# Reordered loads between two stages of a routed block, and a third down chunk of the experts that counts all 128 rows

## The edit

In the passage, SyncE now loads the x1 rows of block 1 and the two halves of the last h2 block before the x1 rows of block 2, which used to come ahead of both. In the experts, GpSimd fills rows 96 to 127 of the third chunk of the down weights (two buffers) and of the gated values with zeros, between its stores of the shared MLP's rows. TensorE waits for the three fills once, before the first down product, and all nine matmuls of a down product read 128 rows.

```diff
             hold(s_tt, 2 * BT)
             load_x1(0)
-            hold(s_tt, 3 * BT)
-            load_x1(2)
             hold(s_x1, GT)
             load_x1(1)
             load_h2_halves(3)
+            hold(s_tt, 3 * BT)
+            load_x1(2)
             hold(s_tt, 3 * BT + 1)
             load_x1(3)
...
+            def zero_rows(b, part):
+                pool.wait_ge(s_u, NBLK - NB + b + 1)
+                pool.memset(part.bitcast(F32), 0.0).then_inc(s_zero, 1)
...
             store_block(0)
+            zero_rows(0, dn_w[CH[2]:P, 0, 2])
             store_block(1)
+            zero_rows(1, dn_w[CH[2]:P, 1, 2])
             load_g(1, range(CT))
             store_block(2)
             store_block(3)
+            zero_rows(2, a3_t[CH[2]:P, 2])
...
-                        mm = pe.matmul(ps[:, 2 + t % 4, :], a3_t[0:CH[c], c, a, t * P:(t + 1) * P],
-                                       dn_w[0:CH[c], e % 2, c, w, :], start=(a == LO and c == 0),
+                        mm = pe.matmul(ps[:, 2 + t % 4, :], a3_t[:, c, a, t * P:(t + 1) * P],
+                                       dn_w[:, e % 2, c, w, :], start=(a == LO and c == 0),
...
             def down_unit(e, t):
+                if isinstance(e, int) and (e, t) == (0, 0):
+                    pe.wait_ge(s_zero, 3)
```

More of the change, by code:

```diff
@@ L323, in routed_block_program @@
         s_put = sem("rows3_stored")
+        s_zero = sem("short_chunk_zeroed")
         block = ctx.enter_context(nc.Block(no_gpsimd_drain=True))
```

## What the kernel has to compute

```
x  = x + mlp_of_token_id(layernorm(x))              # 2048 tokens x 512, 4 weight sets ctx_2048[e]
h2 = layernorm(x)                                   # h2: 2048 x 512
logits = h2 @ router ; top 2 of 8 experts, weights by softmax
shared = (silu(h2 @ Wg) * (h2 @ Wu)) @ Wd           # inner size 1408 = 11 x 128
routed = for each expert: (silu(g @ wg) * (g @ wu)) @ wd   # 640 rows of h2, inner size 352 = 128 + 128 + 96
x  = x + shared + routed                            # all float32
```

## The kernel as it stood

| | |
|---|---|
| median of 3 runs | 784.27 us (783.53 to 785.34) |
| profiled execution | 784.23 us, span 782.5 us |
| TensorE busy | 764.6 us, 98% of the span |
| chain that ended last | PE 92%, DVE 3%, DMA 3% |
| up matmuls of the shared MLP, L1409 | 1032, mean 393 ns |
| down matmuls of the experts, L1535 | 360, mean 395 ns |

### Profiler output for the unedited kernel

How to read it: one execution, slowest core, us unless ns; L and a number is a source line. 1 busy time by engine, 2 the same in 40 slices (tenths; PEclk the granted TensorE clock), 3 DMA queues, 4 the chain that set the end, 5 groups by cost and what they waited for, 6 DMA issues and landing times.

```text
span 782.5 us, 12761 instructions
## 1 busy us (share of the span) xinstructions
PE 764.6 (98%) x3875; PEld 653.2 (83%) x3876; DVE 511.0 (65%) x930; ACT 227.7 (29%) x423; POOL 260.0 (33%) x341
## 2 busy tenths in 40 slices
PE   6899999989999999999999999999999999999997
PEld 5688888867788888888888888889999999999996
DVE  6788899964365777755454554786766666757632
ACT  4222333422121311112212122333443433433411
POOL 4655543300053000144433000075354343453432
PEclk9999999989999999999999999999999999999999
DMA  7362652590102101099998101257665755756422
GB/s 242 92 199 95 174 150 87 163 249 7 41 3 46 40 1 41 15 242 271 246 263 231 40 8 33 80 206 250 205 184 168 215 172 161 219 153 211 129 69 80
DMA packets 99185, 107.20 MB, mean 137 GB/s; under 512 B 20462, under 2 KB 76782, under 8 KB 99152
## 3 DMA queue, kind: packets, MB, share of 16 engines
q0 software_dynamic: 18896, 57.72, 23.4%
q1 hardware_dynamic: 80256, 49.07, 22.5%
HBM read 75.16 MB, written 35.28 MB: 141 GB/s over the span
## 4 chain that ended last, share of the span: by engine, by line
PE 92%; DVE 3%; DMA 3%; issue 1%; POOL 1%; ACT 1%; SPq 0%; DVEq 0%; POOLq 0%; ACTq 0%
PE ps L1409 29%; PE ps L1522 22%; PE ps L1440 15%; PE ps L1337 12%; PE ps L1535 10%; PE ps L1327 2%; DMA rows<-xh_rows 1%; PE ps L1451 1%; DMA acc<-in_ctx 1%; PE ps L1308 1%; DVE area_b L832 1%; DVE area_a L832 1%; DVE ps L940 1%; DMA acc<-in_x,get 0%; PE ps L1467 0%
## 5 line engine op out<-in xcount | busy, mean ns | idle before, releaser
L1409 PE MATMUL ps<-area_b,area_a 128*128 128x512 f32 x1032 | 244.3, 393 | 3.1 <-ACT area_b L644 3.1
L1409 PEld LDWEIGHTS ps<-area_b,area_a 128*128 128x128 f32 x1032 | 195.2, 190 | 44.9 <-ACT area_b L644 3.6
L1522 PE MATMUL ps<-area_a 128*128 (+5 forms) x1152 | 173.6, 308 | 0.0
L1522 PEld LDWEIGHTS ps<-area_a 128*128 128x128 f32 (+1 forms) x1152 | 168.2, 180 | 5.6
L1440 PE MATMUL ps<-area_a 128*128 128x512 f32 x528 | 127.0, 389 | 0.0
L1337 PE MATMUL ps<-area_a,area_b 128*128 x456 | 114.7, 400 | 3.1 <-ACT area_b L644 2.2
L1440 PEld LDWEIGHTS ps<-area_a 128*128 128x128 f32 x528 | 99.0, 188 | 21.0 <-DVE area_a L832 0.4
L1038 DVE TENSOR_TENSOR acc<-acc,ps 128x512 f32<-128x512 f32 x176 | 115.0, 683 | 0.0
L1070 DVE TENSOR_TENSOR gated<-gated,ps 128x512 f32<-128x512 f32 x44 | 30.2, 687 | 119.6 <-PE ps L1409 119.6
L1337 PEld LDWEIGHTS ps<-area_a,area_b 128*128 128x128 f32 x456 | 83.0, 188 | 21.0 <-issue 4.4
L1535 PE MATMUL ps<-area_b 128*128 (+2 forms) x360 | 88.8, 395 | 0.0
(11 more groups left out here) (162 smaller groups left out, 689.5 us busy)
## 6 DMA issues: line engine op xcount, KB each, us to landing
g_rows<-rows SPq DMA_DIRECT2D x160, 64.0 KB
rows<-g_rows POOLq DMA_DIRECT2D x40, 256.0 KB, 5.2
raw_u<-in_L_ffn_w_up_gate SPq DMA_DIRECT2D x32, 256.0 KB, 3.6
raw_u<-n_L_ffn_shared_w_up_gate SPq DMA_DIRECT2D x22, 256.0 KB, 3.4
acc<-in_ctx SPq DMA_DIRECT2D x4, 1024.0 KB, 9.3
acc<-xh_rows SPq DMA_DIRECT2D x4, 1024.0 KB, 5.4
raw_d<-in_L_ffn_w_down SPq DMA_DIRECT2D x16, 256.0 KB, 4.7
acc<-xh_rows SPq DMA_DIRECT2D x12, 256.0 KB, 4.9
```

The costliest lines, as they stand in the source:

```text
L1409: mm = pe.matmul(ps[:, g, :], weights[:, g, w, k, :], h2_t[:, b, m, k, :], start=(i == 0), stop=(i == 3 * KD - 1))
L1522: mm = pe.matmul(ps[0:m, g, 0:n], up_w[:, c, g, w, k, 0:m], g_t[:, e % 2, a, k, t0 * P:t1 * P], start=(i == 0), stop=(i == 3 * KD - 1))
```

## Measured

The kernel now needs 0.91% less time.

| | before | after |
|---|---|---|
| median | 783.9 us (783.39 to 785.34, 4 runs) | 776.5 us (776.17 to 778.83, 4 runs) |
| ratio, 95% interval | | 0.9909 [0.9885, 0.9933] |
| profiled execution, its span | 784.23 us, 782.5 us | 776.28 us, 774.5 us |
| mean granted TensorE clock in it | 0.995 | 1.000 |

The change takes 7.4 us off. The two spans differ by 8.0 us, and the timelines say where; their starts must be lined up first, since the execution after runs 0.8 us ahead from the first stage on, before anything that was changed (its first up matmuls of the shared MLP begin at 142.96, before at 143.75).

The account below looks back on a forecast made before the run. The prediction took TensorE to bound the kernel. It summed 5.4 us from the passage and 2.2 us from the experts to 7.6 us, from 784.3 to 776.7 us, with a range of 774.8 to 780.0 us.

Parts of the forecast that it names:

- The step that says why: Passage: x1 rows queued ahead of the last h2 block delay it; with the new order its tiles come 3 to 4 us earlier.
- The step that the block's issue could not move: Passage: the last h2 block's issues, beginning at 156.78, can hardly start earlier, since they wait for the last scattered rows.
- The term for the passage: TensorE's wait for the last h2 block and the low clock behind it: 5.97 us gained at most, about 5.4 likely.
- The clock as the reason of the second part: Behind the passage's wait, 24 matmuls take 8.43 us for 5.60 at granted clock 0.67, so 2.83 us more are lost.
- The forecast's reading of 0.67: Behind the passage's wait, the granted clock of 0.67 lies between the levels of 1.2 and 2.4 GHz.
- The term for the experts: Experts' 360 down matmuls: 7 ns each for going between 128 and 96 rows, 2.6 us, of which about 2.2 go.
- The strongest way to slower: Late fills, TensorE waiting some 3 us, low clock, h2 wait staying, no row-count gain: near 790 us; chance of slower 0.02.

## Afterwards

### Why the prediction was right, and where it was not

The forecast was 776.7 us against 784.3, and 776.5 against 783.9 was measured. The direction, the place and the total hold, but two of its terms were off, the passage 0.7 us too small and the experts 1.1 us too large. That they nearly cancelled is luck, and so is the 0.8 us by which the profiled execution after was ahead before anything that was changed.

The main cause of the measured outcome is the order of the loads. With the new order alone, and the experts' 96 rows as they were, the kernel took 777.86 us for 784.46 (ratio 0.9914, interval 0.9885 to 0.9944), 6.6 us less where the whole change gave 7.4. Not all of the 6.6 is in every execution: the fastest runs, which kept their clock, were 780.97 us before and 777.23 with the new order alone, 3.7 apart, which is the wait and little more; the rest goes with the low clock, which most runs before had, and with other chances of the single execution. The step that says why, that two megabytes of x1 rows queued ahead of the last h2 block delayed it and that it would come 3 to 4 us earlier without them, was right in kind and too cautious in size: the block's first tiles were turned 5.2 us earlier and its last split copy ended 4.4 us earlier, with about 1.1 us to spare. By how many one-megabyte loads were issued right ahead of it, the first tiles were turned 10.5 us after the block's first issue (two loads), 6.6 to 6.9 us (one) and at most 5.3 us (none). In the changed kernel one such load goes right behind the block, and the 5.3 us stand with it: a load in front costs, that one behind did not. The Trainium skill, page "DMA: Bandwidth & Descriptors", section "Queues, rings and completion order", says that on each DMA engine the descriptors of one issuing engine's ring are consumed in ring order; these three cases agree with that.

The step that the block's issue could not move, because it waits for the last scattered rows, was right: it came at 156.78 before and at 155.99 after, which is the 0.8 us by which that whole execution was ahead; after the change SyncE's queue waited 5.4 us there for those rows.

The term for the passage, 5.4 us likely and 5.97 at most, was mis-sized: the timelines give 6.12, of which 3.30 are the wait (3.14, and 0.16 by which a group overlaps the next when there is no wait) and 2.82 the matmuls behind it. The clock as the reason of the second part was right for most of it: eleven matmuls put into the wait, which left the block's first real matmul where it was, brought the 24 matmuls behind it from 8.43 to 5.79 us, and the granted clock was 0.999 or more in ten of ten runs, against 12 of 40 before. The forecast priced all 2.83 us to the clock. Of these 2.5 are its, 8.43 us less the 5.95 that the same matmuls took behind the same wait at a clock of 1.00; the other 0.35 stayed at that clock, and their cause is not shown. The forecast's reading of 0.67 as lying between the levels of 1.2 and 2.4 GHz fits: in slices of one microsecond the clock was 0.50 for the first five behind the wait and then, past one slice of 0.62, 1.00. It had fallen inside the wait, to 0.61 over the slice from 171 to 172, with TensorE idle since 169.18. The Trainium skill, page "TensorE: Matmul & The Clock Gate", section "Part 1: The HAM clock gate", says that in three measured kernels the gate passed four or eight of eight pulses and no number between; the slices agree, with 0.62 as one in which the level changed.

What the forecast left out is that this loss was not in every execution of the kernel before. In 28 of its 40 runs on two chips the mean granted clock was 0.998 or less, in 12 it was 0.999 or more, and their medians are 785.3 and 781.2 us. A mean does not say where the clock was lost; the one execution of that kernel that was traced lost it in this wait. With the 128 rows alone, one execution had the wait of 3.11 us and kept a clock of 1.00. One profile showed a cost that most runs seem to have, and the sum took it as certain. With the wait gone, no run of the new order lost the clock: it was 0.999 or more in all ten, four of the whole change and six with the order alone.

The term for the experts failed in size. The forecast read a distance of 7 ns between the experts' down matmuls and the shared ones as the price of going between 128 and 96 rows, and 2.2 us from it. Measured: 1.06 us, from 233.54 to 232.54 us between the first down product and the last group, and 0.06 us in that group. A kernel with the 128 rows and the old order of the loads has the same distances as the whole change, and one with the new order and 96 rows has those of before, so it is the row count. With the first matmul's 0.39 us taken off, eighteen in a row went from 0.233 to 0.228 us each, near the 0.226 of the shared MLP, but nine alone between up matmuls only from 0.234 to 0.231. So more than half of the gap in the single nines has another reason. That it lies in going from up to down matmuls and back was not tried.

The strongest way to slower, late fills that hold up TensorE and an x1 load that holds up the last scattered rows, did not come: the three fills took 0.95 to 1.21 us each, the last ended 3.6 us ahead of the first down product, and the last scattered rows were not held up by the earlier x1 load.

### What to carry to other kernels

When TensorE waits for a load, look at what the same queue was given just before it: bulk that is not needed for another 10 us can go behind a load that is needed at once, or be issued while the producer of that load is still working. A wait can cost more than its length, so look at the granted clock of the stretch behind it, in more than one execution. And a rate that differs between two stages is not yet the price of the one difference that one has in mind: here it was worth about half, 1.06 us of a forecast 2.2.

### What the runs showed of the hardware that was not expected

The low clock behind the wait is a matter of the execution: the same wait of 3.1 us ended in 8.43 us for 24 matmuls in one and in 5.95 in another, and the kernel before had a mean clock of 0.998 or less in 28 of 40 runs. A shorter wait can end in it too: behind one of 2.15 us in the first expert, at the end of which TensorE began again at 550.49, the clock was 1.00 at first and 0.50 from 552 to 555 us, in an execution of the kernel that had only the x1 rows of block 1 moved.

The first stage has a late start of its own, in three of the eight profiled executions, well before anything that was changed. TensorE in the kernel with eleven matmuls put into the wait, and then in the one with the new order alone:

```profile
10.06 3.58 PE L1318 MATMUL ps<-area_b 128*128 128x40 f32 x16
13.48 7.16 PE L1308 MATMUL ps<-ident,acc 128*128 128x128 f32 x40
```

```profile
10.00 1.95 PE L1318 MATMUL ps<-area_b 128*128 128x40 f32 x16
11.80 3.01 PE L1308 MATMUL ps<-ident,acc 128*128 128x128 f32 x24
15.27 2.24 PE L1308 MATMUL ps<-ident,acc 128*128 128x128 f32 x16 [0.46 <-DVE area_a L832]
```

The same sixteen small matmuls took 3.58 us for 1.95, though the granted clock of the stretch from 10 to 20 us reads 1.00 in both, and the up matmuls of the shared MLP then began at 145.64 for 142.97. Its cause stays open. It moves a single time by about 2.7 us, as much as the clock, so the parts of a change of 1 to 3 us are better read from distances inside a timeline than from single times.

In two of the eight profiled executions TensorE also waited about 2 us in the first expert for values that stood behind a late weight load (2.15 and 0.23 us in one, 1.5 and 0.4 in the other). Both were of kernels with one of the two moves; a second execution of the first of these had no such wait, so there at least it was not the move alone. The other was traced once, and what made the load late was not tried.
